# VectorE's two maskings of the queries read the product in PSUM

### What does this kernel compute?

```python
xw = x1 in windows of 8 x 8 tokens            # 32 channels, 4 heads of 8
qkv = jnp.einsum('bnc,dc->bnd', xw, w_qkv) + b_qkv
q, k, v = (heads(q), heads(k), heads(v))
q = q * hc ** (-0.5)
sim = jnp.einsum('bhic,bhjc->bhij', q, k) + pos_emb
attn = jax.nn.softmax(sim, axis=-1)
out = jnp.einsum('bhij,bhjc->bhic', attn, v)
```

### What does the change do?

VectorE's maskings take the queries from the product in PSUM instead of from `qs`. The factor of the head's mask times the scale, and the mask times the bias (which was already scaled), are made once in the setup, as two columns each; the masking is a multiplication and an addition in one instruction, with the reordering into windows in its access pattern. It still waits for the semaphore behind ScalarE's copies. ScalarE still writes `qs` and takes its two heads from there. The counts of the setup semaphore rise by two.

```diff
+        q_scale = sb("q_scale", [2 * CA, 2])
+        q_bias = sb("q_bias", [2 * CA, 2])
...
+            eng.wait_ge(setup_dve, 3)
+            v.tensor_scalar(q_scale[:, :], head[:, 0:2], HC ** -0.5, None, ALU.mult).then_inc(setup_dve, 1)
+            v.tensor_scalar(q_bias[:, :], head[:, 0:2], b_q[0:64, :], None, ALU.mult).then_inc(setup_dve, 1)
...
-                def queries(u, img):
+                def queries(u, img, nxt):
                     if u >= 2:
                         eng.wait_ge(pe_st.sem, pe_st.now(img, 2 * u - 2))
                     eng.wait_ge(act_qv.sem, act_qv.now(img, u + 1))
-                    q = qs[:, :].rearrange("p (n t) -> p n t", n=PAIRS)
+                    q = slots.get("qkv", u, nxt)[0:64, 0:512].rearrange("p (w n k) -> p n w k", w=WIN, n=PAIRS)
                     for h in range(2):
-                        last = v.tensor_scalar(qm[0:64, u % 2, :, h * TOK:(h + 1) * TOK], q, head[:, h:h + 1], None,
-                                               ALU.mult)
+                        o = qm[0:64, u % 2, :, h * TOK:(h + 1) * TOK].rearrange("p n (w k) -> p n w k", w=WIN)
+                        last = v.tensor_scalar(o, q, q_scale[:, h:h + 1], q_bias[:, h:h + 1], ALU.mult, ALU.add)
                     last.then_inc(dve_qm.sem, 1)
```

More of the change, by code:

```diff
@@ L538, in _ @@
             nc.tensor.matmul(large[0][:, 0:1], ones, st[:, 1:2], start=True, stop=True).then_inc(setup_pe, 1)
-            eng.wait_ge(setup_dve, 9)
+            eng.wait_ge(setup_dve, 11)
             def program(i, layer1, layer0, slots):
@@ L1094, in _ @@
                 v.memset(qp[:, :, r:r + 1], 0.0).then_inc(setup_dve, 1)
-            eng.wait_ge(setup_dve, 6)
+            eng.wait_ge(setup_dve, 8)
             v.memset(qp[0:64, 0, :], 0.0).then_inc(setup_dve, 1)
@@ L1341, in program @@
                         if u + 2 < UNITS:
-                            queries(u + 2, i)
+                            queries(u + 2, i, 0)
                             value_rest(u + 2, i, 0)
@@ L1400, in program @@
                     for u in range(2):
-                        queries(u, n)
+                        queries(u, n, 1)
                         value_rest(u, n, 1)
```

### What does the profiler show before the change?

One profiled execution on the slowest core, in us unless ns is written; L12 is line 12 of the kernel. 1 busy time (PEld: TensorE's weight loads), 2 busy tenths in 40 slices (PEclk: granted clock), 3 DMA queues, 4 the chain that ended last, 5 costly groups with the idle time before them and its releaser, 6 DMA issues.

```text
span 11680.6 us, 233170 instructions
## 1 busy us (share of the span) xinstructions
PE 9996.6 (86%) x92418; PEld 7930.8 (68%) x92418; DVE 7814.1 (67%) x11209; ACT 6975.6 (60%) x9665; POOL 3158.1 (27%) x1551
## 2 busy tenths in 40 slices
PE   6888888888888888888888888888888888888887
PEld 4666666666666666666666766666666666666666
DVE  5677676676766766667667676676676766766665
ACT  4556665566655666556666556665566655666555
POOL 1223232232222322223223222232232222322222
PEclk8999999999999999999999999999999999999998
DMA  2101111011111111110111101111011110111101
GB/s 43 35 21 23 35 37 35 21 23 36 37 35 25 18 36 36 36 30 13 37 36 36 36 18 26 36 37 35 21 23 36 37 35 21 23 36 37 36 21 21
DMA packets 1695777, 354.70 MB, mean 30 GB/s; under 512 B 1626000, under 2 KB 1629072, under 8 KB 1694608
## 3 DMA queue, kind: packets, MB, share of 16 engines
q1 hardware_dynamic: 1620880, 204.15, 11.5%
q10 hardware_dynamic: 73728, 134.25, 3.0%
HBM read 136.87 MB, written 134.22 MB: 23 GB/s over the span
## 4 chain that ended last, share of the span: by engine, by line
issue 38%; PE 29%; POOL 13%; DVE 12%; ACT 7%; ACTq 1%; SPq 1%; DMA 0%; POOLq 0%; DVEq 0%
POOL pr L1440 8%; PE large L728 6%; PE large L802 4%; DVE qm L1284 2%; PE large L592 2%; PE large L655 2%; PE large L719 2%; PE large L675 2%; PE large L659 1%; DVE g L1327 1%; PE large L732 1%; PE large L582 1%; PE small L699 1%; PE large L558 1%; ACT pr L1009 1%
## 5 line engine op out<-in xcount | busy, mean ns | idle before, releaser
L1440 POOL TENSOR_TENSOR pr<-pr 128x1024 bf16<-128x1024 f32 x1024 | 2023.9, 1976 | 6345.2 <-ACT pr L1009 6325.0
L728 PE MATMUL large<-qm,ks 128*128 128x256 f32 x8192 | 2911.6, 457 | 116.9 <-issue 110.6
L1009 ACT ACTIVATE pr<-large 128x1024 f32<-128x1024 f32 x1024 | 1048.7, 1024 | 1239.8 <-PE large L732 1227.1
L675 PE MATMUL large<-ks,qm 128*128 128x128 bf16 x8192 | 741.5, 259 | 954.7 <-ACT qm L956 579.0
L728 PEld LDWEIGHTS large<-qm,ks 128*128 128x128 f32 x8192 | 1447.2, 221 | 134.1 <-issue 133.4
L1284 DVE TENSOR_SCALAR qm<-qs,head 64x512 f32<-64x512 f32 x1024 | 919.8, 936 | 905.4 <-PE large L732 521.6
L1267 DVE TENSOR_REDUCE mx<-large 128x16 f32<-128x1024 f32 x1024 | 1205.6, 1219 | 451.3 <-PE large L675 439.1
L732 PEld LDWEIGHTS large<-mt,pick 128*128 128x128 bf16 x8192 | 874.2, 107 | 744.3 <-issue 186.6
L675 PEld LDWEIGHTS large<-ks,qm 128*128 128x128 bf16 x8192 | 641.4, 116 | 987.8 <-issue 986.5
L732 PE MATMUL large<-mt,pick 128*128 128x128 bf16 x8192 | 1215.4, 233 | 0.0
L571 PE MATMUL large<-qp,conv_w 128*128 128x512 bf16 x4608 | 1043.4, 380 | 14.7 <-DVE qp L1188 14.7
(11 more groups left out here) (138 smaller groups left out, 19128.1 us busy)
## 6 DMA issues: line engine op xcount, KB each, us to landing
gfo<-x SPq DMA_DIRECT2D x512, 256.0 KB, 4.1
out<-planes ACTq DMA_DIRECT2D x512, 256.0 KB, 2.2
vt<-vs SPq DMA_DIRECT2D x2048, 32.0 KB, 2.9
qm<-pos_t SPq DMA_DIRECT2D x16, 64.0 KB
ks<-c_eye SPq DMA_DIRECT2D x16, 32.0 KB
xt<-L_conv_W SPq DMA_DIRECT2D x2, 144.0 KB
dft_h<-c_dft_h SPq DMA_DIRECT2D x1, 128.0 KB
inv_h<-c_inv_h SPq DMA_DIRECT2D x1, 128.0 KB
```

What stands on the lines that cost most here:

```text
L675: last = nc.tensor.matmul(p[:, (2 * a + hp) * 128:(2 * a + hp + 1) * 128], q_hi, k_hi, start=True, stop=True)
L728: nc.tensor.matmul(o, ks[:, u % 2, 4 * s + a, :], qm[:, u % 2, 4 * s + a, :], start=True, stop=False)
L1009: act(pr[:, s, :, :], slots.get("st", 2 * u + s)[:, :].rearrange("p (a n) -> p a n", a=4), ACT.Exp)\
L1440: eng.tensor_tensor(w.bitcast(bf16)[:, 0::2], w, w.bitcast(bf16)[:, 1::2], ALU.subtract)\
```

### How fast was the old version?

| | before |
|---|---|
| time, median of 3 runs | 11695.56 us (11681.98 to 11696.95) |
| profiled execution, its own time | 11682.45 us |
| its span | 11680.6 us |
| TensorE matmuls busy | 9996.6 us, 86% |
| VectorE busy | 7814.1 us, 67% |
| ScalarE busy | 6975.6 us, 60% |
| GpSimd busy | 3158.1 us, 27% |
| mean granted TensorE clock | 0.92 |

### What was expected?

The prediction took TensorE's waits before the scores as the path: 154 us gained, less 43 us and some 20 us, about 90 us off, giving 11,605 us, between 11,520 and 11,700 us.

### Faster or slower?

The edit saved 1.1% of the run time.

The kernel after took 11560.69 us (median of 4 runs, 11539.26 to 11574.08) against 11692.55 us before (median of 4 runs, 11681.98 to 11696.95). The ratio is 0.9887 with a 95% interval of 0.9870 to 0.9904: 132 us, or 1.1%, faster.

The account below looks back on a forecast made before the run.

Parts of the forecast that it names:

- Held-up and free maskings have two prices: VectorE's maskings: a pair alone takes 0.87 us, one behind a GpSimd instruction 2.83 us; reading PSUM would escape that lock.
- A masking from PSUM costs about 0.65 us: VectorE's maskings: scaled from the copy out of PSUM, 1.3 us a pair; total from 919.8 to 665 us.
- VectorE's other work stays the same: VectorE outside the maskings: no change counted; the forecast has only the maskings' 255 us less work.
- The 171 waits of TensorE before the scores that ended with VectorE's part: TensorE before the scores: 171 of 407 waits, 374.2 us, gain 0.9 us each on average, 154 us.
- The 43 us: Loss set against the gain: perhaps 100 free pairs that come last or push other work, 0.43 us each.
- The rest, 20 us: Loss set against the gain: some 20 us that other waits take back.
- The way to the other side: PSUM read still blocked or colliding with ScalarE on the bank: about 150 us lost, 11,840 us; slower had chance 0.10.
- the 90 us forecast: Whole kernel: about 90 us off, from 154 us gained less 43 us and some 20 us; faster had chance 0.74.

### Why the prediction came out right, and which terms did not

The main cause of the 132 us is that VectorE's maskings are no longer held up by GpSimd's instructions. In the kernel before, 237 of 512 pairs of maskings overlapped a GpSimd instruction and took 2.87 us on average, where the 275 others took 0.87 us. After the change every pair takes 1.52 us, whether GpSimd works or not. With the maskings reading and writing SBUF as before, but in the form with an accumulator, which runs at 0.73 us each and is not held up either, the kernel took 11569.74 us, 0.9907 of before; with them as a product of two SBUF tensors, 0.68 us when free but up to 2.89 us behind GpSimd, it took 11752.29 us, 1.0053 of before. So the part of the result that is told apart is whether the maskings can be held up, not which memory they read. How much of it is VectorE's own time and how much GpSimd's, whose busy time fell by 56 us, was not told apart.

The Trainium skill says this of the two engines in "SBUF — State Buffer", section "Who interferes with whom": a VectorE instruction in a two-port mode, or with two SBUF inputs against a GpSimd instruction that reads SBUF, takes turns with GpSimd on one pair of ports, for a whole instruction each; a tensor times a scalar can be in such a mode, but not in the form that writes out its accumulator. The traces of the three forms between SBUF tensors agree: 2648 ns at most for the plain one, 2885 ns for the product, 741 ns for the one with the accumulator. And the Trainium skill's "VectorE: DVE Perf Modes", section "Why PSUM operands drop a tier", says that an operand in PSUM leaves f32 at one element a cycle; the trace agrees, with 800 ns against the 477 ns of the plain masking between SBUF tensors.

Point by point:

- **Held-up and free maskings have two prices, and reading PSUM leads out of the first.** Right. The forecast had it from two pairs of one timeline; in the count of all 512 pairs no free pair of before is above 0.88 us, no pair that overlaps a GpSimd instruction is below 1.33 us, and none of after is above 1.53 us.
- **A masking from PSUM costs about 0.65 us, the 1024 of them 665 us.** This term was mis-sized: 0.80 us and 779.0 us. I had scaled it from a copy out of PSUM, which has one operation and no scalars. Reading in straight runs left it at 0.80 us, so the access pattern is not the reason. The free pair thus lost 0.65 us and not 0.43 us, and the held-up pair gained 1.35 us on average and not 1.5 us. VectorE's maskings lost 141 us of work and not 255 us.
- **VectorE's other work stays the same.** The forecast took this for granted, and it is not so. Other instructions that GpSimd can hold up now meet it instead: the clearing of the sign bit in the Fourier filter (line 1262 before, 1267 after) went from 726 to 818 ns on average, with 24 of its 320 instructions above 0.9 us where 5 were. Over the whole engine the busy time fell by 123 us.
- **The 171 waits of TensorE before the scores that ended with VectorE's part gain 154 us, less 43 us for free pairs that come last.** This step failed. Those waits fell from 374.2 us to 238.9 us, 135 us less, but the waits that end with ScalarE's own masking rose from 579.0 to 685.0 us, from 236 to 282 in number. With both, TensorE's idle time before the scores fell by 30 us. I had allowed for ScalarE's part to be close behind, with 0.9 us a wait where 1.5 us was the full gain; it was closer. The 43 us can't be read from the waits by themselves.
- **The rest, 20 us, is taken back elsewhere.** It went the other way. TensorE's idle time over the span fell by 51 us, from 1684.0 to 1633.4 us, 20 us of it outside the wait before the scores. And its busy time fell by 58 us for the same 92418 matmuls. The mean granted clock rose from 0.920 to 0.926; with its two levels of 2.4 and 1.2 GHz, that is a share at the lower level of 16.0% and 14.8%, or about 1870 and 1710 us. The two parts make up the 109 us by which the profiled spans differ. The kernel with the accumulator form shows the same split: 62 us less idle, 69 us less busy, clock 0.929; but the profiled execution is its fastest, and the three others had 0.924 to 0.926. That the clock stood higher is measured; that it did so because the waits became shorter was not isolated. Busy time doesn't simply follow idle time: it was 32 us below that of before in the product form, whose idle time was 107 us above, and 36 us below with the tiny instruction that can be held up put ahead of the maskings, where idle time was 12 us above. Nor is the clock the whole of the gain. The kernel before took 11662.78 us in its one execution at 0.925; the executions at 0.924 to 0.926 of the changed kernel, of the accumulator form and of the kernel that reads PSUM straight through took between 11564.19 and 11596.91 us, 66 to 99 us less at about the same clock. Within the changed kernel alone the time went from 11574.08 us at 0.926 to 11539.26 at 0.930.
- **The way to the other side: still held up, or a collision with ScalarE on the bank.** It did not happen. No masking took over 805 ns, also where ScalarE's copy of the keys reads the same bank, in other partitions, at the same time.

So the 90 us forecast and the 132 us measured rest on the same mechanism, but the sum's terms were off on both sides: too much expected at the waits before the scores, nothing from TensorE's busy time. Idle time, which is all that the sum was about, fell by 51 us in the profiled executions; that the gain reached the 90 us and passed them came with the 58 us of busy time, and was luck.

### What carries over to other kernels?

Look at the minimum, median and maximum of a VectorE instruction and not at its mean: 469, 477 and 2648 ns told more here than 936 ns, and the timeline said who held it up. Where an instruction that stands before a wait of TensorE can be held up by GpSimd, a slower form that can't be is worth trying, be it a read from PSUM or the accumulator form. Expect less on the path than the sum of the waits that end with it, because the next engine's part (here ScalarE's masking, from 579.0 to 685.0 us) becomes the last, and expect other instructions to be held up instead.

### What did the runs show of the hardware that I had not expected?

A held-up VectorE instruction pays for the time that it waits, whatever its size: two elements a partition took 161 ns at the median and up to 2415 ns. An f32 instruction of one element a partition with two inputs in SBUF did so too, in the kernel after (timeline; start us, duration us):

```profile
4192.09 1.90 POOL L1445 TENSOR_TENSOR pr<-pr 128x1024 bf16<-128x1024 f32 x1 [4.54 <-ACT pr L1011]
4192.11 1.90 DVE L1154 TENSOR_TENSOR st<-st 128x1 f32<-128x1 f32 x1
...
4194.04 0.16 DVE L1155 TENSOR_TENSOR st<-st 128x1 f32<-128x1 f32 x1
```

It starts 0.02 us behind GpSimd's instruction and ends with it, after 1.90 us; the like one behind it takes 0.16 us. And one pair of maskings could be held up twice, by two GpSimd instructions in a row: the pair of 4.62 us in the kernel before consists of one masking of 2.58 us and one of 2.11 us, and each ends 0.28 us behind the end of one of the two.
